# A page loop of routed experts: transposes issued ahead of the up products, three buffers of f16 halves, half of every page scaled on ScalarE

## The chip, the cores and the metric

The kernel runs on one core of a Trainium2 chip. The metric is the device time of one execution in microseconds (us). TensorE (PE) multiplies matrices, VectorE (DVE) and ScalarE (ACT) do elementwise work, GpSimd (POOL) issues indirect DMAs here, SyncE (SP) issues plain ones. Each engine takes its own instructions in the order in which they are written; engines wait for each other by semaphores.

## The reference

The input is 16 images of 64 channels by 32 by 32. A block of two binary convolutions comes first. Then every pixel is a token of 64 features, which a gate sends to 2 of 16 experts; each expert is a gated network with 128 hidden features:

```python
logits = jnp.einsum('bsd,de->bse', x, gate_w) + gate_b
probs = jax.nn.softmax(logits, axis=-1)
top_probs, top_idx = jax.lax.top_k(probs, 2)
top_probs = top_probs / jnp.sum(top_probs, axis=-1, keepdims=True)
dispatch = jnp.sum(jax.nn.one_hot(top_idx, n_experts, dtype=x.dtype) * top_probs[..., None], axis=-2)
h1 = jnp.einsum('bsd,edh->bseh', x, w1)
h2 = jnp.einsum('bsd,edh->bseh', x, w2)
hidden = jax.nn.silu(h1) * h2
expert_out = jnp.einsum('bseh,eho->bseo', hidden, w3)
return jnp.einsum('bseo,bse->bso', expert_out, dispatch)
```

The convolutions see each pixel normalized over channels, the experts see the normalized result of the convolutions, and each stage adds its input back.

## The kernel before

The program has three stages in time. A front stage does the convolutions, the gate and the routing; it writes every token as one row (its 64 features, 4 expert offsets, 4 weights, its number) into a table of pages in HBM. A page is 128 tokens that share one set of four experts, `PER_LINE = 4`. The **page stage** then runs over `PAGES = 147` pages, `BY = 4` pages to a group, 37 groups. A last stage reads the results back, transposes and stores them.

For page n the page stage does this:

- `turn_rows(g)`, once for a group: PE transposes the four pages' rows; ACT copies them to `xs` (`rows_high`), DVE writes the rounding rest (`rows_low`).
- `experts_of(n)`: PE's sequencer loads the four experts' offsets from the page into registers. It is the TENSOR_LOAD below.
- `up_product(n)`: 8 matmuls of 256 columns into `up[n % 2]`, two for each of four experts; 128 columns of an expert's 256 are its gate, 128 its value.
- `silu(n)` on ACT and `hide(n)` on DVE: `hidden = silu(gate) * weight * value`. On even pages DVE does it in four instructions, one for each expert, with the weight as a scalar. On odd pages ACT first scales the values of all four experts into `scaled`, and DVE multiplies once.
- `turn_hidden(n)`: PE transposes `hidden` into `turn[n % 2]`; `hidden_high` (ACT) and `hidden_low` (DVE) split it into two f16 halves, `hidden_hi` and `hidden_lo`, two buffers of each.
- `down_product(n)`: 8 matmuls of the halves with the experts' last weights, into a quarter of the one bank `lines`, which holds the four pages of a group.
- Once for a group: `low_copy(g)` (ACT) reads the low sums from `lines`, `add_halves(g)` (DVE) adds them to the high sums, and POOL scatters the rows to HBM.

The loop's order is written out by hand and is the same for all engines: iteration n has the up products of page n, the transposes of page n - 2, and the down products of page n - LAG, with `LAG = 4`. `low_copy` and `add_halves` stand at the head of the iteration that `last_down` names, the one after the group's last down product:

```python
last_down = {BY * g + pages_of(g) + LAG: g for g in range(GROUPS)}
```

`rows_high` and `rows_low` stand at the end of every iteration with n % 4 == 2. Since all groups share the bank `lines`, the first down product of a group waits until DVE has added up the group before:

```python
if k == 0 and g:
    pe.wait_ge(result_ready, g)
```

Of the kernel before, what the change touches and what calls it, by code (L numbers as in the profile page):

```python
# [5 lines left out]
ALU = mybir.AluOpType  # L6
# [9 lines left out]
P = 128  # L16
# [33 lines left out]
def metaformer_kernel(nc, x, w1, gamma1, beta1, mean1, var1, w2, gamma2, beta2, mean2, var2,  # L50
# [16 lines left out]
    PAYLOADS = 3  # L67
    LOADS = 8
    OUTS = 4
    LAG = 4  # L70
    TAPS = [(i, j) for i in range(KH) for j in range(KW)]
    assert C == D == 64 and 2 * C == P and HID == P and CH == 2 and E == 16 and TILES == 16

# [5 lines left out]
    with ExitStack() as ctx:  # L79
        def sb(name, shape, dt):  # L80
            return ctx.enter_context(nc.sbuf_tensor(name, shape, dt))
# [101 lines left out]
        page_in = [sb(f"page_in{i}", [P, BY, ROW], F32) for i in range(LOADS)]  # L183
        xs = [sb(f"xs{i}", [P, CW], F32R) for i in range(2)]
        act_s = [sb(f"act_s{i}", [P, CW], F32) for i in range(2)]
        scaled = sb("scaled", [P, CW], F32)
        hidden = [sb(f"hidden{i}", [P, CW], F32) for i in range(2)] + [sq[:, 0:CW]]
        hidden_hi = [sb(f"hidden_hi{i}", [P, CW], F16) for i in range(2)]
        hidden_lo = [sb(f"hidden_lo{i}", [P, CW], F16) for i in range(2)]
        low_sum = [sb(f"low_sum{i}", [P, BY, D], F32) for i in range(2)]  # L190
        result = [sb(f"result{i}", [P, BY, D], F32) for i in range(LOADS)]
        result_in = [up_w[:, 2 * q:2 * q + 2, :, :, :].rearrange("p e a m h -> p (e a m h)").bitcast(F32)
# [40 lines left out]
        page_loaded = [sem(f"page_loaded{i}") for i in range(LOADS)]  # L233
        rows_turned, xs_hi_ready, xs_ready = sem("rows_turned"), sem("xs_hi_ready"), sem("xs_ready")
        up_ready, silu_done, hidden_done = sem("up_ready"), sem("silu_done"), sem("hidden_done")
        hidden_turned, hi_done, lo_done = sem("hidden_turned"), sem("hi_done"), sem("lo_done")
        down_done, low_read, result_ready = sem("down_done"), sem("low_read"), sem("result_ready")
        returned = [sem(f"returned{i}") for i in range(LOADS)]
# [158 lines left out]
        def _(act):  # L397
# [128 lines left out]
            def silu(n):  # L526
                act.wait_ge(up_ready, n + 1)
                if n >= 2:
                    act.wait_ge(hidden_done, n - 1)
                gates = up[n % 2][:, :].rearrange("p (j m h) -> p j m h", j=PER_LINE, m=2)[:, :, 0, :]  # L530
                last = act.activation(act_s[n % 2][:, :].rearrange("p (j h) -> p j h", j=PER_LINE), gates, ACT.Silu)  # L531
# [40 lines left out]
        def _(pe):  # L572
# [193 lines left out]
            def down_product(n, experts):  # L766
                pe.wait_ge(lo_done, n + 1)
                g, k = n // BY, n % BY
                if k == 0 and g:
                    pe.wait_ge(result_ready, g)  # L770
                weights = down_w[:, :, :].rearrange("p e w -> p (e w)")
                at = k * 2 * D
                for j, e in enumerate(experts):
                    pe.matmul(lines[:, at:at + 2 * D], hidden_hi[n % 2][:, j * P:(j + 1) * P],  # L774
                              weights[:, bass.ds(e, 2 * D)], start=(j == 0), stop=False, skip_group_check=True)
                    last = pe.matmul(lines[:, at:at + D], hidden_lo[n % 2][:, j * P:(j + 1) * P],  # L776
                                     weights[:, bass.ds(e, D)], start=False, stop=(j == PER_LINE - 1),
                                     skip_group_check=True)
                last.then_inc(down_done, 1)
# [29 lines left out]
        def _(dve):  # L809
# [352 lines left out]

            def hide(n):
                g, k = n // BY, n % BY
                dve.wait_ge(silu_done, n + 1)
                if n >= 3:
                    dve.wait_ge(hidden_turned, n - 2)
                if n % 2 == 1:
                    dve.tensor_tensor(hidden[n % 3][:, :], scaled[:, :], act_s[n % 2][:, :], ALU.mult)\  # L1169
                        .then_inc(hidden_done, 1)  # L1170
                    return
                values = up[n % 2][:, :].rearrange("p (j m h) -> p j m h", j=PER_LINE, m=2)[:, :, 1, :]
                for j in range(PER_LINE):
                    at = slice(j * HID, (j + 1) * HID)
                    last = dve.scalar_tensor_tensor(  # L1175
                        out=hidden[n % 3][:, at], in0=values[:, j, :],
                        scalar=page_in[g % LOADS][:, k, AT_WEIGHT + j:AT_WEIGHT + j + 1],
                        in1=act_s[n % 2][:, at], op0=ALU.mult, op1=ALU.mult)
                last.then_inc(hidden_done, 1)

            def hidden_low(n):
                dve.wait_ge(hi_done, n + 1)
                dve.tensor_tensor(hidden_lo[n % 2][:, :], turn[n % 2][:, :], hidden_hi[n % 2][:, :], ALU.subtract)\  # L1183
                    .then_inc(lo_done, 1)

            def add_halves(g):
# [51 lines left out]
```

## Time and profile before

| | us |
|---|---|
| median of 3 runs | 737.34 (737.17 to 745.98) |
| the profiled execution | 736.43 |
| its span in the trace | 733.9 |

The span is the time from the first to the last instruction that the trace shows; 2.5 us lie around it. A PE instruction that takes its weights from a register is shown with its weight load apart (PEld). Names: `lines<-down_w,hidden_hi` is a down product, `up<-up_w,xs` an up product, `turn<-ident,hidden` a transpose, `small<-ident,page_in` a transpose of rows. The third buffer of `hidden` lies in an older tensor, so it is shown as `sq`.

### The profile page before, as it was taken

What the parts mean: (1) busy time and instruction counts of PE and PEld (TensorE: products, weight loads), DVE (VectorE), ACT (ScalarE), POOL (GpSimd) and SP (SyncE); (2) the same over time, 40 slices, a digit from 0 to 9 for tenths busy, and PEclk for the clock granted to TensorE, in tenths of its full rate; (3) what the DMA queues carried; (4) which work ended last, traced back from release to release, by engine and by line L of the source; (5) the groups of instructions that cost most, each with busy time, mean ns of one, the idle gap of its engine ahead of it and who ended that gap; (6) DMA issues with size and microseconds to landing.
All of it is one profiled execution on the core that took longest, in us unless ns stands there. A gap on an engine that the chain in (4) does not pass through costs nothing.

```text
span 733.9 us, 14022 instructions
## 1 busy us (share of the span) xinstructions
PE 546.0 (74%) x4166; PEld 450.1 (61%) x4166; DVE 473.0 (64%) x1197; ACT 366.7 (50%) x843; POOL 336.1 (46%) x336
## 2 busy tenths in 40 slices
PE   5478786858287866100799999999999999999925
PEld 3266474635164644000788888888888888888824
DVE  5248578743574748930477777777777777777725
ACT  5242324333145242000577777777777777777710
POOL 2132648473458485976034444434444444444430
PEclk9697668777575767555799999999999999999966
DMA  7911010101010000000301111111011111100029
GB/s 282 235 38 32 19 41 25 40 26 38 11 44 22 14 25 15 13 30 30 68 20 26 32 32 30 32 33 34 24 42 33 26 32 33 30 25 13 13 87 371
DMA packets 39011, 36.99 MB, mean 50 GB/s; under 512 B 26995, under 2 KB 31310, under 8 KB 38432
## 3 DMA queue, kind: packets, MB, share of 16 engines
q1 hardware_dynamic: 28992, 22.71, 11.5%
q0 software_dynamic: 8800, 9.20, 4.1%
q10 hardware_dynamic: 1152, 4.19, 1.4%
q8 instruction: 41, 0.67, 0.4%
q14 instruction: 26, 0.21, 0.1%
HBM read 16.95 MB, written 19.75 MB: 50 GB/s over the span
## 4 chain that ended last, share of the span: by engine, by line
PE 41%; POOL 20%; issue 15%; ACT 9%; DVE 8%; DMA 5%; SPq 1%; POOLq 0%; DVEq 0%; ACTq 0%
POOL pages L348 12%; PE up L751 10%; PE turn L762 9%; PE up L753 8%; POOL rstd L369 5%; ACT scaled L537 5%; PE lines L774 4%; ACT act_s L531 2%; PE up L616 2%; DVE hidden L1169 2%; PE up L602 2%; DMA pages<-up_w 2%; PE lines L776 2%; PE turn L640 2%; PE small L630 2%
## 5 line engine op out<-in xcount | busy, mean ns | idle before, releaser
L390 POOL DMA_INDIRECT results<-result,page_in x147 | 144.5, 983 | 218.0 <-DVE result L1192 182.8
L751 PE MATMUL up<-up_w,xs 128*128 x588 | 167.0, 313 | 2.0 <-DVE xs L1160 2.0
L753 PE MATMUL up<-up_w,xs 128*128 x588 | 153.3, 288 | 0.0
L348 POOL DMA_INDIRECT pages<-payload,slot_int x128 | 128.8, 1006 | 37.4 <-issue 37.4
L751 PEld LDWEIGHTS up<-up_w,xs 128*128 128x128 f32 x588 | 112.0, 190 | 7.9 <-issue 2.6
L531 ACT ACTIVATE act_s<-up 128x512 f32<-128x512 f32 x147 | 89.1, 606 | 49.0 <-PE up L753 47.6
L753 PEld LDWEIGHTS up<-up_w,xs 128*128 128x128 f32 x588 | 112.0, 191 | 0.2
L546 ACT ACTIVATE hidden_hi<-turn 128x512 f16<-128x512 f32 x147 | 90.0, 612 | 33.6 <-PE lines L776 30.5
L1183 DVE TENSOR_TENSOR hidden_lo<-turn,hidden_hi 128x512 f16<-128x512 f32 x147 | 101.0, 687 | 2.7 <-ACT hidden_hi L546 0.8
L369 POOL TENSOR_TENSOR rstd<-var_eps,minus_half 128x16 f32<-128x16 f32 x16 | 47.5, 2970 | 103.2 <-ACT var_eps L428 84.5
L537 ACT ACTIVATE scaled<-up,page_in 128x128 f32<-128x128 f32 x292 | 82.8, 374 | 0.0
L774 PE MATMUL lines<-down_w,hidden_hi 128*128 x588 | 73.6, 222 | 2.7 <-DVE hidden_lo L1183 0.9
L762 PE MATMUL turn<-ident,hidden 128*128 128x128 f32 x392 | 61.3, 279 | 11.1 <-issue 4.3
L776 PE MATMUL lines<-down_w,hidden_lo 128*128 x588 | 69.4, 193 | 0.0
L1169 DVE TENSOR_TENSOR hidden<-scaled,act_s 128x512 f32<-128x512 f32 x49 | 33.9, 693 | 53.6 <-ACT scaled L537 53.6
L616 PE MATMUL up<-sign,conv_w 128*128 128x512 bf16 x192 | 61.9, 488 | 6.0 <-ACT sign L410 4.8
L774 PEld LDWEIGHTS lines<-down_w,hidden_hi 128*128 128x128 f16 x588 | 54.4, 97 | 11.3 <-issue 11.0
L1175 DVE SCALAR_TENSOR_TENSOR hidden<-up,page_in,act_s 128x128 f32<-128x128 f32 x196 | 55.0, 344 | 3.5 <-ACT act_s L531 2.9
L762 PEld LDWEIGHTS turn<-ident,hidden 128*128 128x128 f32 x392 | 41.2, 141 | 25.1 <-issue 17.5
L776 PEld LDWEIGHTS lines<-down_w,hidden_lo 128*128 128x128 f16 x588 | 53.4, 98 | 1.2
L957 DVE TENSOR_TENSOR x_ln<-turn,xc 128x512 f32<-128x512 f32 x16 | 11.1, 692 | 64.8 <-PE turn L640 64.8
L732 PE MATMUL small<-ident,page_in 128*64 128x128 f32 x147 | 22.9, 280 | 36.6 <-DMA page_in<-pages 36.6
(183 smaller groups left out, 853.9 us busy)
## 6 DMA issues: line engine op xcount, KB each, us to landing
pages<-up_w SPq DMA_DIRECT2D x4, 1406.0 KB, 9.9
page_in<-pages SPq DMA_DIRECT2D x36, 152.0 KB, 2.4
x_in<-in_x SPq DMA_DIRECT2D x8, 512.0 KB, 3.5
up_w<-results SPq DMA_DIRECT2D x8, 512.0 KB, 7.0
out<-up_raw ACTq DMA_DIRECT2D x8, 512.0 KB, 5.4
results<-result,page_in POOLq DMA_INDIRECT x147, 2.2
up_raw<-in_L_ffn_w SPq DMA_DIRECT2D x4, 512.0 KB, 14.4
pages<-payload,slot_int POOLq DMA_INDIRECT x128, 2.2
```

What stands on the lines that cost most here:

```text
L348: pool.indirect_dma_start(out=pages, out_offset=bass.IndirectOffsetOnAxis(ap=slot_int[q % PAYLOADS][:, t:t + 1], axis=0), in_=payload[q % ...
L369: pool.tensor_tensor(rstd[:, n, :], var_eps[:, n, :], minus_half[:, :], ALU.pow)\
L390: pool.indirect_dma_start(out=results, out_offset=bass.IndirectOffsetOnAxis(ap=page_in[g % LOADS][:, k, AT_TOKEN:AT_TOKEN + 1].bitcast(U32 ...
L531: last = act.activation(act_s[n % 2][:, :].rearrange("p (j h) -> p j h", j=PER_LINE), gates, ACT.Silu)
L537: last = act.activation(scaled[:, j * HID:(j + 1) * HID], up[1][:, (2 * j + 1) * HID:(2 * j + 2) * HID], ACT.Copy, scale=page_in[g % LOADS ...
L546: act.activation(hidden_hi[n % 2][:, :], turn[n % 2][:, :], ACT.Copy).then_inc(hi_done, 1)
L751: pe.matmul(target, xs[g % 2][:, k * P:(k + 1) * P], weights[:, bass.ds(e * 4, 2 * HID)], start=True, stop=False)
L753: last = pe.matmul(target, xs[g % 2][:, k * P:(k + 1) * P], weights[:, bass.ds(e * 4 + 2 * HID, 2 * HID)], start=False, stop=True)
L762: last = pe.transpose(turn[n % 2][:, j * P:(j + 1) * P], hidden[n % 3][:, j * P:(j + 1) * P], ident[:, :])
L774: pe.matmul(lines[:, at:at + 2 * D], hidden_hi[n % 2][:, j * P:(j + 1) * P], weights[:, bass.ds(e, 2 * D)], start=(j == 0), stop=False, sk ...
L776: last = pe.matmul(lines[:, at:at + D], hidden_lo[n % 2][:, j * P:(j + 1) * P], weights[:, bass.ds(e, D)], start=False, stop=(j == PER_LIN ...
L1183: dve.tensor_tensor(hidden_lo[n % 2][:, :], turn[n % 2][:, :], hidden_hi[n % 2][:, :], ALU.subtract)\
```

## The change

On PE, iteration n now has the transposes of page n - 2 first, then the up products of page n, then the down products of page n - 3 (`LAG = 3`), then the row transposes and the load of offsets. The f16 halves have three buffers, and `hidden_high` and `hidden_low` take page n - 2 where they took page n - 3. On every page ACT scales the values of two experts (`SCALED = 2`) into one of two buffers; DVE does the other two with two scalar instructions and then multiplies the scaled two in one instruction of 256 columns. The wait for silu and the wait for scaling are two semaphores. New buffers lie in tensors that the front stage has done with.

```diff
-    LAG = 4
+    LAG = 3
+    SCALED = 2
...
-        scaled = sb("scaled", [P, CW], F32)
+        scaled = [sq[:, CW:HW], branch1[:, CW:HW]]
...
-        hidden_hi = [sb(f"hidden_hi{i}", [P, CW], F16) for i in range(2)]
-        hidden_lo = [sb(f"hidden_lo{i}", [P, CW], F16) for i in range(2)]
+        late = branch1[:, 0:CW].bitcast(F16)
+        hidden_hi = [sb(f"hidden_hi{i}", [P, CW], F16) for i in range(2)] + [late[:, 0:CW]]
+        hidden_lo = [sb(f"hidden_lo{i}", [P, CW], F16) for i in range(2)] + [late[:, CW:2 * CW]]
...
-                if n % 2 == 1:
-                    g, k = n // BY, n % BY
-                    if n >= 3:
-                        act.wait_ge(hidden_done, n - 1)
-                    for j in range(PER_LINE):
-                        last = act.activation(scaled[:, j * HID:(j + 1) * HID],
-                                              up[1][:, (2 * j + 1) * HID:(2 * j + 2) * HID], ACT.Copy,
-                                              scale=page_in[g % LOADS][:, k, AT_WEIGHT + j:AT_WEIGHT + j + 1])
-                last.then_inc(silu_done, 1)
+                act.activation(act_s[n % 2][:, :].rearrange("p (j h) -> p j h", j=PER_LINE), gates, ACT.Silu)\
+                    .then_inc(silu_done, 1)
+                g, k = n // BY, n % BY
+                for j in range(SCALED):
+                    last = act.activation(scaled[n % 2][:, j * HID:(j + 1) * HID],
+                                          up[n % 2][:, (2 * j + 1) * HID:(2 * j + 2) * HID], ACT.Copy,
+                                          scale=page_in[g % LOADS][:, k, AT_WEIGHT + j:AT_WEIGHT + j + 1])
+                last.then_inc(scaled_done, 1)
...
-                if n >= 2:
-                    act.wait_ge(down_done, n - 1)
-                act.activation(hidden_hi[n % 2][:, :], turn[n % 2][:, :], ACT.Copy).then_inc(hi_done, 1)
+                if n >= 3:
+                    act.wait_ge(down_done, n - 2)
+                act.activation(hidden_hi[n % 3][:, :], turn[n % 2][:, :], ACT.Copy).then_inc(hi_done, 1)
...
-                if 0 <= n - 3 < PAGES:
-                    hidden_high(n - 3)
+                if 0 <= n - 2 < PAGES:
+                    hidden_high(n - 2)
...
             for n in range(PAGES + LAG):
+                if 0 <= n - 2 < PAGES:
+                    turn_hidden(n - 2)
                 if n < PAGES:
                     up_product(n, experts[n])
+                if 0 <= n - LAG < PAGES:
+                    down_product(n - LAG, experts.pop(n - LAG))
                 if n % BY == 1 and n // BY + 1 < GROUPS:
                     turn_rows(n // BY + 1)
                 if n + 1 < PAGES:
                     experts[n + 1] = experts_of(n + 1)
-                if 0 <= n - 2 < PAGES:
-                    turn_hidden(n - 2)
-                if 0 <= n - LAG < PAGES:
-                    down_product(n - LAG, experts.pop(n - LAG))
...
-                if n % 2 == 1:
-                    dve.tensor_tensor(hidden[n % 3][:, :], scaled[:, :], act_s[n % 2][:, :], ALU.mult)\
-                        .then_inc(hidden_done, 1)
-                    return
                 values = up[n % 2][:, :].rearrange("p (j m h) -> p j m h", j=PER_LINE, m=2)[:, :, 1, :]
-                for j in range(PER_LINE):
+                dve.wait_ge(silu_done, n + 1)
+                for j in range(SCALED, PER_LINE):
...
+                dve.wait_ge(scaled_done, n + 1)
+                dve.tensor_tensor(hidden[n % 3][:, 0:SCALED * HID], scaled[n % 2][:, 0:SCALED * HID],
+                                  act_s[n % 2][:, 0:SCALED * HID], ALU.mult).then_inc(hidden_done, 1)
...
-                if 0 <= n - 3 < PAGES:
-                    hidden_low(n - 3)
+                if 0 <= n - 2 < PAGES:
+                    hidden_low(n - 2)
```

How the instructions stand at the places that matter, before and after. An ISA row is the weight load of a matmul whose operand comes from a register.

On DVE before, around the sum of a group: `rows_low` is L1160, `add_halves` L1192, `hidden_low` L1183, `hide` L1175 and L1169.

```order
L1175 SCALAR_TENSOR_TENSOR sq<-up0,page_in3,act_s0 128x128 x3
L1160 TENSOR_TENSOR xs0<-small,xs0 64x512 [waits xs_hi_ready]
L1183 TENSOR_TENSOR hidden_lo0<-turn0,hidden_hi0 128x512 [waits hi_done]
L1169 TENSOR_TENSOR hidden0<-scaled,act_s1 128x512 [waits hidden_turned,silu_done]
L1192 TENSOR_TENSOR result2<-lines,low_sum0 128x256 [waits low_read]
L1183 TENSOR_TENSOR hidden_lo1<-turn1,hidden_hi1 128x512 [waits hi_done]
```

A page's work stands between `rows_low` and `add_halves`. On DVE after, the same place (`rows_low` is L1161, `add_halves` L1191, `hidden_low` L1182, `hide` L1172 and L1177):

```order
L1172 SCALAR_TENSOR_TENSOR sq<-up0,page_in3,act_s0 128x128 [waits silu_done,hidden_turned]
L1172 SCALAR_TENSOR_TENSOR sq<-up0,page_in3,act_s0 128x128
L1177 TENSOR_TENSOR sq<-sq,act_s0 128x256 [waits scaled_done]
L1161 TENSOR_TENSOR xs0<-small,xs0 64x512 [waits xs_hi_ready]
L1191 TENSOR_TENSOR result2<-lines,low_sum0 128x256 [waits low_read]
L1182 TENSOR_TENSOR hidden_lo1<-turn1,hidden_hi1 128x512 [waits hi_done]
```

`rows_low` and `add_halves` now stand next to each other, both behind the `hide` of the group's third page. On ACT before, around `low_copy` (L554; `rows_high` is L524, `hidden_high` L546):

```order
L531 ACTIVATE act_s0<-up0 128x512 [waits hidden_done,up_ready]
L524 ACTIVATE xs0<-small 64x512 [waits up_ready,rows_turned]
L546 ACTIVATE hidden_hi0<-turn0 128x512 [waits down_done,hidden_turned]
L531 ACTIVATE act_s1<-up1 128x512 [waits hidden_done,up_ready]
L537 ACTIVATE scaled<-up1,page_in3 128x128 [waits hidden_done]
L537 ACTIVATE scaled<-up1,page_in3 128x128 x3
L554 ACTIVATE low_sum0<-lines 128x256 [waits result_ready,down_done]
```

ACT too had a page's work between the two. On ACT after (`low_copy` is L555, `rows_high` L527):

```order
L534 ACTIVATE act_s0<-up0 128x512 [waits hidden_done,up_ready]
L538 ACTIVATE sq<-up0,page_in3 128x128 x2
L527 ACTIVATE xs0<-small 64x512 [waits up_ready,rows_turned]
L555 ACTIVATE low_sum0<-lines 128x256 [waits result_ready,down_done]
L547 ACTIVATE hidden_hi1<-turn1 128x512 [waits down_done,hidden_turned]
```

`low_copy` follows `rows_high` at once. On PE before, at a group's first down product, from the last up product on:

```order
L753 MATMUL up0<-up_w,xs0 128x256
L737 TENSOR_LOAD page_in6
L762 MATMUL turn0<-ident,hidden1 128x128 [waits lo_done,hidden_done]
L762 MATMUL turn0<-ident,hidden1 128x128 x3
L774 ISA [waits result_ready,lo_done]
L774 MATMUL lines<-down_w,hidden_hi0 128x128
L776 MATMUL lines<-down_w,hidden_lo0 128x64
```

The load of offsets and the transposes stood between the up products and the down products. On PE after, the end of the up products and a group's first down product:

```order
L754 ISA
L754 MATMUL up1<-up_w,xs1 128x256
L775 ISA [waits result_ready,lo_done]
L775 MATMUL lines<-down_w,branch1 128x128
L777 MATMUL lines<-down_w,branch1 128x64
```

The down products now follow the up products directly; the load and the transposes stand behind the down products, so all of them are queued behind the wait for `result_ready`.

## Rows read from the trace of the kernel before

**Rows 1.** The page's parts 1 and 5: busy us, count; busy us, mean ns | idle.

```profile
PE 546.0 (74%) x4166; PEld 450.1 (61%) x4166; DVE 473.0 (64%) x1197; ACT 366.7 (50%) x843; POOL 336.1 (46%) x336
...
L537 ACT ACTIVATE scaled<-up,page_in 128x128 f32<-128x128 f32 x292 | 82.8, 374 | 0.0
```

**Rows 2.** Busy time by stretch: stretch, PE, PEld, DVE, ACT, POOL, granted clock, DMA.

```profile
400.00:680.00 280.00, 264.41 (x2500) 234.74 (x2500) 211.89 (x479) 215.64 (x535) 117.92 (x120) 1.00 0.12 30
```

**Rows 3.** Who waited for whom, 400 to 680 us: us in total, times, longest.

```profile
DVE hidden L1169 <- ACT scaled L537: 43.8, 40, 1.7
...
ACT hidden_hi L546 <- PE lines L776: 24.7, 30, 0.9
PEld turn L762 <- issue: 21.2, 63, 0.5
PEld lines L774 <- issue: 8.4, 30, 0.4
```

**Rows 4.** Timeline, PE over one page: start us, us, instruction.

```profile
500.01 0.36 PE L751 MATMUL up<-up_w,xs 128*128 x1
...
500.94 0.29 PE L753 MATMUL up<-up_w,xs 128*128 x1
...
501.46 0.63 PE L762 MATMUL turn<-ident,hidden 128*128 128x128 f32 x4 [0.23 <-issue]
...
501.92 0.22 PE L774 MATMUL lines<-down_w,hidden_hi 128*128 x1
...
502.23 0.19 PE L776 MATMUL lines<-down_w,hidden_lo 128*128 x1
...
502.26 0.36 PE L751 MATMUL up<-up_w,xs 128*128 x1
```

**Rows 5.** Timeline, all engines, from that page to a group's first down product.

```profile
501.27 0.60 ACT L531 ACTIVATE act_s<-up 128x512 f32<-128x512 f32 x1 [0.40 <-PE up L753]
...
501.76 1.14 ACT L537 ACTIVATE scaled<-up,page_in 128x128 f32<-128x128 f32 x4
...
502.76 0.41 ACT L554 ACTIVATE low_sum<-lines 128x256 f32<-128x256 f32 x1
...
502.93 0.69 DVE L1169 TENSOR_TENSOR hidden<-scaled,act_s 128x512 f32<-128x512 f32 x1 [0.63 <-ACT scaled L537]
...
503.18 0.28 PE L753 MATMUL up<-up_w,xs 128*128 x1
...
503.54 0.42 DVE L1192 TENSOR_TENSOR result<-lines,low_sum 128x256 f32<-128x256 f32 x1
...
503.60 0.63 PE L762 MATMUL turn<-ident,sq 128*128 128x128 f32 x4
503.87 0.68 DVE L1183 TENSOR_TENSOR hidden_lo<-turn,hidden_hi 128x512 f16<-128x512 f32 x1
504.24 0.23 PE L774 MATMUL lines<-down_w,hidden_hi 128*128 x1
...
504.65 0.19 PE L776 MATMUL lines<-down_w,hidden_lo 128*128 x1
...
504.82 0.38 PE L751 MATMUL up<-up_w,xs 128*128 x1
```

**Rows 6.** Timeline: first up products of two next pages; two scalar instructions on DVE.

```profile
507.16 0.36 PE L751 MATMUL up<-up_w,xs 128*128 x1
...
509.40 0.36 PE L751 MATMUL up<-up_w,xs 128*128 x1
...
513.87 0.60 DVE L1175 SCALAR_TENSOR_TENSOR sq<-up,page_in,act_s 128x128 f32<-128x128 f32 x2
```

**Rows 7.** Timeline, the stage's start: the two halves of `xs`.

```profile
351.23 0.59 ACT L524 ACTIVATE xs<-small 64x512 fp32r<-64x512 f32 x1 [42.61 <-PE small L732]
351.86 0.68 DVE L1160 TENSOR_TENSOR xs<-small,xs 64x512 fp32r<-64x512 f32 x1 [31.61 <-ACT xs L524]
```

**Rows 8.** One line's instructions, 400 to 680 us: duration ns least/median/most.

```profile
L737 PEldq TENSOR_LOAD <-page_in x119: 327/331/335, 402.4 to 679.6; - x119
```

More of the change, by code:

```diff
@@ L235, in metaformer_kernel @@
         up_ready, silu_done, hidden_done = sem("up_ready"), sem("silu_done"), sem("hidden_done")
+        scaled_done = sem("scaled_done")
         hidden_turned, hi_done, lo_done = sem("hidden_turned"), sem("hi_done"), sem("lo_done")
@@ L530, in silu @@
                 gates = up[n % 2][:, :].rearrange("p (j m h) -> p j m h", j=PER_LINE, m=2)[:, :, 0, :]
-                last = act.activation(act_s[n % 2][:, :].rearrange("p (j h) -> p j h", j=PER_LINE), gates, ACT.Silu)
-                if n % 2 == 1:
-                    g, k = n // BY, n % BY
-                    if n >= 3:
-                        act.wait_ge(hidden_done, n - 1)
-                    for j in range(PER_LINE):
-                        last = act.activation(scaled[:, j * HID:(j + 1) * HID],
-                                              up[1][:, (2 * j + 1) * HID:(2 * j + 2) * HID], ACT.Copy,
-                                              scale=page_in[g % LOADS][:, k, AT_WEIGHT + j:AT_WEIGHT + j + 1])
-                last.then_inc(silu_done, 1)
+                act.activation(act_s[n % 2][:, :].rearrange("p (j h) -> p j h", j=PER_LINE), gates, ACT.Silu)\
[6 more added lines that the diff above has]
+                last.then_inc(scaled_done, 1)
             def hidden_high(n):
                 act.wait_ge(hidden_turned, n + 1)
-                if n >= 2:
-                    act.wait_ge(down_done, n - 1)
-                act.activation(hidden_hi[n % 2][:, :], turn[n % 2][:, :], ACT.Copy).then_inc(hi_done, 1)
+                if n >= 3:
+                    act.wait_ge(down_done, n - 2)
+                act.activation(hidden_hi[n % 3][:, :], turn[n % 2][:, :], ACT.Copy).then_inc(hi_done, 1)
             def low_copy(g):
@@ L773, in down_product @@
                 for j, e in enumerate(experts):
-                    pe.matmul(lines[:, at:at + 2 * D], hidden_hi[n % 2][:, j * P:(j + 1) * P],
+                    pe.matmul(lines[:, at:at + 2 * D], hidden_hi[n % 3][:, j * P:(j + 1) * P],
                               weights[:, bass.ds(e, 2 * D)], start=(j == 0), stop=False, skip_group_check=True)
-                    last = pe.matmul(lines[:, at:at + D], hidden_lo[n % 2][:, j * P:(j + 1) * P],
+                    last = pe.matmul(lines[:, at:at + D], hidden_lo[n % 3][:, j * P:(j + 1) * P],
                                      weights[:, bass.ds(e, D)], start=False, stop=(j == PER_LINE - 1),
@@ L1164, in hide @@
                 g, k = n // BY, n % BY
-                dve.wait_ge(silu_done, n + 1)
                 if n >= 3:
                     dve.wait_ge(hidden_turned, n - 2)
-                if n % 2 == 1:
-                    dve.tensor_tensor(hidden[n % 3][:, :], scaled[:, :], act_s[n % 2][:, :], ALU.mult)\
-                        .then_inc(hidden_done, 1)
-                    return
                 values = up[n % 2][:, :].rearrange("p (j m h) -> p j m h", j=PER_LINE, m=2)[:, :, 1, :]
-                for j in range(PER_LINE):
+                dve.wait_ge(silu_done, n + 1)
+                for j in range(SCALED, PER_LINE):
                     at = slice(j * HID, (j + 1) * HID)
-                    last = dve.scalar_tensor_tensor(
+                    dve.scalar_tensor_tensor(
                         out=hidden[n % 3][:, at], in0=values[:, j, :],
@@ L1178, in hide @@
                         in1=act_s[n % 2][:, at], op0=ALU.mult, op1=ALU.mult)
-                last.then_inc(hidden_done, 1)
+                dve.wait_ge(scaled_done, n + 1)
+                dve.tensor_tensor(hidden[n % 3][:, 0:SCALED * HID], scaled[n % 2][:, 0:SCALED * HID],
+                                  act_s[n % 2][:, 0:SCALED * HID], ALU.mult).then_inc(hidden_done, 1)
             def hidden_low(n):
                 dve.wait_ge(hi_done, n + 1)
-                dve.tensor_tensor(hidden_lo[n % 2][:, :], turn[n % 2][:, :], hidden_hi[n % 2][:, :], ALU.subtract)\
+                dve.tensor_tensor(hidden_lo[n % 3][:, :], turn[n % 2][:, :], hidden_hi[n % 3][:, :], ALU.subtract)\
                     .then_inc(lo_done, 1)
```

## The prediction

> **What bounds the kernel now.** I read the page first, then the stretches, the waits, and last the timeline. Over the whole span PE is the busiest engine, at 74% [rows 1]. Between 400 and 680 us, in the middle of the page stage, PE is busy 264.41 of 280 us, DVE 211.89 and ACT 215.64, at a granted clock of 1.00 [rows 2]. So PE is the engine to watch, and DVE and ACT have a quarter of their time free. The change touches nothing outside the page stage, so the sum is made for that stage alone.
>
> The waits tell what PE's idle time is. PEld waits 21.2 us ahead of the transposes and 8.4 us ahead of the down products, both on "issue", that is, on nothing that the profile shows [rows 3]. DVE waits for the scaling 43.8 us and ACT for the down products 24.7 us [rows 3], but these engines have slack. PE does not wait for the slow odd pages: the transposes at 503.60 start before the DVE product of 502.93 ends at 503.62 [rows 5]; they are a page older. So the half-and-half scaling and the third buffer take away waits that PE does not feel.
>
> In the timeline a page goes: up products 500.01 to 500.94 (first to last start, 0.93), 0.52 to the transposes, 0.46 to the down products, 0.31 to the last of them, 0.03 to the next page [rows 4], in all 2.25 us. The 0.52 holds the load of offsets in PE's sequencer, 331 ns in the median [rows 8]; on the next page the same gap is 503.18 to 503.60, 0.42 [rows 5]. Take 0.47.
>
> The 8.4 us ahead of the down products come 30 times, once for a group [rows 3]: this is the wait for `result_ready`. Its chain is in rows 5. ACT scales until 502.90, starts `low_copy` at 502.76, DVE multiplies from 502.93, adds from 503.54 to 503.96, and PE starts the down products at 504.24, 0.28 later. Without the wait they would have started 0.46 behind the transposes of 503.60, at 504.06. So it costs some 0.2 us here, and the down products behind it are slow too (504.24 to 504.65, 0.41). Four pages take 500.01 to 509.40, 9.39 us: 2.25, 2.56 with this wait, 2.34 with the row transposes (504.82 to 507.16), and 2.24 [rows 4 to 6].
>
> **The change part by part.** *DVE's and ACT's work.* ACT scales 2 x 147 = 294 blocks where it scaled 292 [rows 1]: no cost. On DVE two scalar instructions take 0.60 [rows 6], so four took at most 1.20; for the product of 256 columns I take the 0.42 of the sum, which has 256 columns too, and the product of 512 took 0.69 [rows 5]. Two pages took at most 1.20 + 0.69 = 1.89 and will take 2 x (0.60 + 0.42) = 2.04: 0.08 or more a page, of the 0.5 that DVE has free (a quarter of 2.3). The price is zero as long as PE is the bound, and with a DVE that bound it would be 147 x 0.1 = 15 us.
>
> *Three buffers and LAG = 3.* ACT's wait for the down products goes; it was not on PE's path. Price zero.
>
> *The new order on PE.* A page has the same matmuls, the same load and the same waits. What is gained in one place is lost in another: the load's gap now lies between the down products and the transposes. With the values above: transposes to up products 0.46, up products 0.93, then between 0.03 (as from down to up) and 0.13 (the spacing of up products, 0.93 / 7), down products 0.31, gap 0.47: 2.20 to 2.30. I take 2.23 for a plain page, and 2.34 for the page with row transposes, as before. The bounds: if the sequencer gets ahead under the transposes and hides the whole load, the gap falls from 0.47 to the 0.13 of a plain spacing, and a page takes 1.9; if it is never ahead, the down products take 0.41 and the page 2.4.
>
> *The sum of a group.* This is the part that decides. `LAG = 3` moves `low_copy` and `add_halves` to the head of iteration 4g + 3, directly behind `rows_high` and `rows_low`, which end iteration 4g + 2. Before, a page's work lay between the two. And PE now waits for the sum sooner after the up products. Call U the first up product of iteration 4g + 2, and follow the chain to the first down product of iteration 4g + 3:
>
> - U to silu: 500.01 to 501.27, 1.26; silu to scaling: 501.27 to 501.76, 0.49 [rows 4, 5].
> - Four scalings take 1.14 [rows 5] and one alone 0.37 [rows 1], so each further one adds 0.26. Two end at U + 1.75 + 0.63 = U + 2.38, and ACT's next instruction starts 0.14 ahead of that, as at 502.76 before 502.90: `rows_high` at U + 2.24.
> - `rows_high` takes 0.59, and `rows_low` starts 0.04 behind its end and takes 0.68 [rows 7]: U + 2.87 to U + 3.55. DVE is free for it: two scalar instructions from U + 1.89 and a product of 0.42 behind the scaling end at about U + 2.84.
> - `low_copy` (0.41) runs on ACT beside `rows_low` and is hidden: it ends at U + 3.2.
> - `add_halves` starts 0.09 ahead of the end of the instruction before it (503.87 against 503.96), takes 0.42, and PE follows 0.28 later: U + 3.46, U + 3.88, **U + 4.16** [rows 5].
>
> Without the wait these down products would start a page and the up products later, U + 2.23 + 0.93 + 0.1 = U + 3.26. So PE stands still for 0.9 us in every group where it stood for 0.2. Behind the waiting down products stand, in PE's own queue, the load, the transposes of page 4g + 2 and the up products of page 4g + 4; nobody can pass. From the first down product on: 0.41 to the last, as at 504.24, 0.47 for the load's gap, 0.46 to the up products: 1.34.
>
> So four pages take 4.16 + 1.34 (two pages) + 2.23 + 2.34 = 10.07 us where they took 9.39: 0.68 more. It happens in 35 of the 37 groups: the first has no group before it, and the last has no row transposes in front of it. 35 x 0.68 = 23.8 us. The profiled execution took 736.43 us, 733.9 of it the span; what lies around the span stays, so the changed one should take 736.4 + 23.8 = **760 us**. That execution lies 0.9 below the median of 737.34, which is within the rounding of the terms. About 2%, some 15 us, is what a measurement of this kernel tells from no change.
>
> The bounds of this case: the two plain pages of a group 0.2 dearer each give 35 x 0.4 = 14 more, 774; 0.15 cheaper each and the chain 0.05 shorter give 12 less, 748.
>
> **The rivals.** *No change: the sequencer gets ahead.* Under the transposes, which PE starts first now, the sequencer could run ahead far enough to hide the load on the two plain pages: 0.34 x 2 = 0.68 less in four pages, exactly the price of the wait: 736; with half of it, 748. For it: PE has 0.46 of transposes to work on while the sequencer goes on. Against it: the gap ahead of the transposes, with 8 up products to work on, was 0.42 to 0.52, more than the load's own 0.33.
> The Trainium skill, "TensorE: Matmul & The Clock Gate", gives PE a queue 64 instructions deep in its table of specifications. By that, a page's instructions would all fit in, the load would be hidden in either order, and the sum would be this rival's. This case's trace disagrees, with its 0.47 at plain pages.
>
> *Faster: the load is hidden everywhere.* If a page is as short as its matmuls, 0.46 + 0.93 + 0.13 + 0.31 + 0.13 = 1.96, and the load behind the waiting down products is hidden as well, four pages take 4.16 + 1.0 + 1.96 + 2.07 = 9.19, 0.20 less than before: 736.4 - 36 x 0.20 = 729. If besides the sum of a group comes 0.5 earlier than my chain has it, they take 8.69, and the time is 711. For it speaks that DVE and ACT have a quarter of their time free; against it, that both take their instructions in order, and that the order puts the group's instructions in one row, behind a page's.
>
> *Slower still: the halves get in each other's way.* ACT and DVE now read the same page's `up` at the same time. If they had to take turns, DVE's 0.5 for two blocks would come behind ACT's, and the chain to the sum would be 4.67 long: 35 x 0.5 = 18 more, 778. For it: the rows show no such pair on one page. Against it: `low_copy` reads `lines` on ACT until 503.17, beside DVE's product, and both have their usual lengths [rows 5].
>
> **How the numbers follow.** The forecast has 0.65, no change 0.17, faster 0.10, the halves in each other's way 0.05, and 0.03 stays for what I don't see. The range takes in the forecast's bounds, the upper half of the no-change case and no more: 740 to 775. Faster by over 2% (below 722.6) gets 0.09. Within 2% (up to 752.1): the no-change case, 0.17, and the forecast's low end, 0.06, make 0.23. Slower gets the rest, 0.68.
>
> **What would show it.** In the waits after: PE's down products waiting for DVE's sum about once a group with some 0.9 us each, more than 30 us in all in 280. In the timeline: `xs`, then `result`, next to each other on DVE, and the down products 0.3 behind. The first up products of four pages about 10.1 us apart, the plain pages still at 2.2; POOL's scatters and the front stage as before. The prediction is wrong if the first down product of a group starts less than 3.6 us behind U, or if a plain page falls under 2.0 us: then the load was hidden, and the order on PE was worth more than I give it.

## The result, and the profile after

The changed kernel takes 760.89 us in the median of ten executions (756.02 to 771.12), the kernel before 737.7; the ratio is 1.0278, with a 95% interval of 1.023 to 1.0325. Some executions of either kernel are in a slower state and are left out of the ratio, so it is a little below the quotient of the medians. The forecast was 760, slower. The profiled execution of the changed kernel took 756.21 us, 753.7 of it the span.

Where the time is can be told more exactly from the traces than from the totals, since the front stage varies by some microseconds between executions. The first line below is of the kernel before, the second of the changed one: the first matmul of each pair of up products, with its first and last start in us. The page stage takes 343.2 us before and 366.5 after, 23.3 more.

```profile
L751 PE MATMUL up<-up_w,xs x588: 274/287/574, 352.7 to 695.9; 128*128 x196
```

```profile
L752 PE MATMUL up<-up_w,xs x588: 276/282/574, 350.0 to 716.5; 128*128 x196
```

The front stage ended 2.7 us earlier in this execution, and the rest comes to 0.8 less, so its total is only 19.8 above the 736.43 of before.

One line of DVE tells the pace: `add_halves` runs once for four pages. Before (first line), 30 of them between 400 and 680 us start from 400.1 to 672.7, so 29 spacings of 9.40; after, 28 start from 407.9 to 679.4, 27 spacings of 10.06.

```profile
L1192 DVE TENSOR_TENSOR result<-lines,low_sum x30: 416/418/421, 400.1 to 672.7; 128x256 f32<-128x256 f32 x30
```

```profile
L1191 DVE TENSOR_TENSOR result<-lines,low_sum x28: 425/425/426, 407.9 to 679.4; 128x256 f32<-128x256 f32 x28
```

The stretch from 400 to 680 us of the changed kernel answers to [rows 2]: PE is busy 235.40 us where it was 264.41, at the same granted clock of 1.00. Nobody else took the time; DVE and ACT are less busy too.

```profile
400.00:680.00 280.00, 235.40 (x2341) 210.93 (x2339) 207.60 (x501) 205.93 (x504) 109.28 (x112) 1.00 0.12 29
```

The waits of the same stretch answer to [rows 3] (engine, line, whom it waited for: us in total, times, longest). PE's down products now wait for DVE's sum, 27 times, 23.5 us in all. The wait of ACT for PE's down products no longer stands in the list, nor does DVE's for the scaling.

```profile
PEld lines L775 <- issue: 28.8, 27, 1.1
...
PE lines L775 <- DVE result L1191: 23.5, 27, 0.9
```

The timeline of one group shows the chain link by link, from the first up product of iteration 4g + 2 (start us, us, instruction).

```profile
504.77 0.36 PE L752 MATMUL up<-up_w,xs 128*128 x1
...
506.00 0.60 ACT L534 ACTIVATE act_s<-up 128x512 f32<-128x512 f32 x1 [0.35 <-PE up L754]
...
506.50 0.62 ACT L538 ACTIVATE sq<-up,page_in 128x128 f32<-128x128 f32 x2
...
507.00 0.58 ACT L527 ACTIVATE xs<-small 64x512 fp32r<-64x512 f32 x1
...
507.23 0.42 DVE L1177 TENSOR_TENSOR sq<-sq,act_s 128x256 f32<-128x256 f32 x1
...
507.47 0.37 ACT L555 ACTIVATE low_sum<-lines 128x256 f32<-128x256 f32 x1
...
507.67 0.68 DVE L1161 TENSOR_TENSOR xs<-small,xs 64x512 fp32r<-64x512 f32 x1
...
508.39 0.42 DVE L1191 TENSOR_TENSOR result<-lines,low_sum 128x256 f32<-128x256 f32 x1
...
509.06 0.23 PE L775 MATMUL lines<-down_w,hidden_hi 128*128 x1 [0.87 <-DVE result L1191]
...
509.95 0.63 PE L763 MATMUL turn<-ident,sq 128*128 128x128 f32 x4 [0.27 <-issue]
...
510.34 0.36 PE L752 MATMUL up<-up_w,xs 128*128 x1
```

On DVE `xs` and `result` stand next to each other; PE follows the sum 0.25 later, having stood idle for 0.87. From the up product of 504.77 to the down product of 509.06 it is 4.29 us, and 1.28 from there to the next up product.

### The profile page after: what moved, and what is told of

Read it like the earlier page. It is cut to its first block, busy times and chain, and to the rows that moved or that the text cites. A ratio compares the mean times of both kernels' runs of the same rounds, so it can differ in the third digit from the quotient of the medians.

```text
span 753.7 us, 14095 instructions
## 1 busy us (share of the span) xinstructions
PE 527.3 (70%) x4166; PEld 437.6 (58%) x4166; DVE 485.5 (64%) x1269; ACT 370.9 (49%) x845; POOL 336.8 (45%) x336
## 4 chain that ended last, share of the span: by engine, by line
PE 34%; DVE 19%; POOL 18%; issue 15%; ACT 7%; DMA 4%; SPq 1%; DVEq 0%; POOLq 0%
POOL pages L351 11%; PE turn L763 9%; PE up L752 5%; PE up L754 5%; POOL rstd L372 5%; PE lines L775 4%; DVE xs L1161 3%; ACT act_s L534 3%; PE up L603 2%; PE small L733 2%; DVE hidden_lo L1182 2%; DVE result L1191 2%; DVE hidden L1172 2%; DMA pages<-up_w 2%; PE turn L641 2%
## 5 line engine op out<-in xcount | busy, mean ns | idle before, releaser
L752 PE MATMUL up<-up_w,xs 128*128 x588 | 160.6, 304 | 1.6 <-DVE xs L1161 1.6
L754 PE MATMUL up<-up_w,xs 128*128 x588 | 148.0, 284 | 0.0
L1182 DVE TENSOR_TENSOR hidden_lo<-turn,hidden_hi 128x512 f16<-128x512 f32 x98 | 67.6, 689 | 37.8 <-ACT hidden_hi L547 37.7
L547 ACT ACTIVATE hidden_hi<-turn 128x512 f16<-128x512 f32 x98 | 58.4, 596 | 39.5 <-PE turn L763 37.4
L1172 DVE SCALAR_TENSOR_TENSOR hidden<-up,page_in,act_s 128x128 f32<-128x128 f32 x196 | 59.6, 346 | 27.2 <-ACT act_s L534 27.1
L775 PE MATMUL lines<-down_w,hidden_hi 128*128 x392 | 51.9, 225 | 21.4 <-DVE result L1191 21.4
L775 PEld LDWEIGHTS lines<-down_w,hidden_hi 128*128 128x128 f16 x392 | 35.0, 97 | 30.4 <-issue 26.2
L777 PE MATMUL lines<-down_w,hidden_lo 128*128 x392 | 48.2, 193 | 0.0
L1161 DVE TENSOR_TENSOR xs<-small,xs 64x512 fp32r<-64x512 f32 (+1 forms) x37 | 25.2, 681 | 33.1 <-ACT xs L527 32.0
L1182 DVE TENSOR_TENSOR branch<-turn,branch 128x512 f16<-128x512 f32 x49 | 33.8, 689 | 18.9 <-ACT branch L547 18.9
L538 ACT ACTIVATE sq<-up,page_in 128x128 f32<-128x128 f32 x148 | 45.9, 366 | 0.0
```

The source lines that it names most:

```text
L547: act.activation(hidden_hi[n % 3][:, :], turn[n % 2][:, :], ACT.Copy).then_inc(hi_done, 1)
L752: pe.matmul(target, xs[g % 2][:, k * P:(k + 1) * P], weights[:, bass.ds(e * 4, 2 * HID)], start=True, stop=False)
L754: last = pe.matmul(target, xs[g % 2][:, k * P:(k + 1) * P], weights[:, bass.ds(e * 4 + 2 * HID, 2 * HID)], start=False, stop=True)
L775: pe.matmul(lines[:, at:at + 2 * D], hidden_hi[n % 3][:, j * P:(j + 1) * P], weights[:, bass.ds(e, 2 * D)], start=(j == 0), stop=False, sk ...
L1172: dve.scalar_tensor_tensor(out=hidden[n % 3][:, at], in0=values[:, j, :], scalar=page_in[g % LOADS][:, k, AT_WEIGHT + j:AT_WEIGHT + j + 1] ...
L1182: dve.tensor_tensor(hidden_lo[n % 3][:, :], turn[n % 2][:, :], hidden_hi[n % 3][:, :], ALU.subtract)\
```

## The experiments

The theory is that of the prediction: the sum of a group, queued behind the row halves, holds PE. Two rivals were set against it for the runs: A, that the new order on PE costs the time, and B, that the scaling of two blocks on every page does. In the ratios below the kernel before is 1; it was run again beside the experiments and took 740.17 us in the median beside e1 to e4 and 738.09 beside e5 to e8.

**e1: the sum ahead of the row halves.**

```diff
-                if n in last_down:
-                    low_copy(last_down[n])
                 if 0 <= n - 2 < PAGES:
                     hidden_high(n - 2)
                 if n < PAGES:
                     silu(n)
+                if n + 1 in last_down:
+                    low_copy(last_down[n + 1])
```

The same was done on DVE with `add_halves`. What was expected:

> The changed kernel, but low_copy and add_halves stand ahead of rows_high and rows_low at the end of iteration 4g + 2, not behind them. Theory (the group's sum, queued behind the row halves, holds PE): the chain from the first up product of iteration 4g + 2 to the group's first down product falls from 4.3 to about 3.5 us, four pages from 10.05 to 9.3, so about 27 us less than the changed kernel: 729 to 736 us. Rival A (the order on PE costs the time, with the load's gap ahead of the transposes): no change, 756 to 762. Rival B (scaling two blocks on every page costs it): no change, 756 to 762.

It took 732.18 us, ratio 0.9891 (0.9814 to 0.9968). First the pace, then one group of its timeline:

```profile
L1191 DVE TENSOR_TENSOR result<-lines,low_sum x30: 416/418/420, 405.0 to 672.6; 128x256 f32<-128x256 f32 x30
```

```profile
503.68 0.36 PE L752 MATMUL up<-up_w,xs 128*128 x1
...
505.90 0.40 ACT L555 ACTIVATE low_sum<-lines 128x256 f32<-128x256 f32 x1
...
506.46 0.42 DVE L1191 TENSOR_TENSOR result<-lines,low_sum 128x256 f32<-128x256 f32 x1
...
506.91 0.69 DVE L1161 TENSOR_TENSOR xs<-small,xs 64x512 fp32r<-64x512 f32 x1
...
507.12 0.23 PE L775 MATMUL lines<-down_w,hidden_hi 128*128 x1
```

Four pages take 9.23 us and the chain 3.44 in this group (503.68 to 507.12). The time lies in the theory's range. Two instructions, one on each of two engines, in another place give back all that the change cost; PE's instructions are the same as in the changed kernel. Both rivals expected no change. A part of the wait is left: PE starts its down products 0.24 behind the sum (506.46 + 0.42 = 506.88, then 507.12).

**e2: LAG = 4.**

```diff
-    LAG = 3
+    LAG = 4
```

> The changed kernel with LAG = 4, so that the sum of a group stands at the head of iteration 4g + 4, a page's work behind the row halves; the order on PE within an iteration, the three buffers and the scaling stay. Theory: the wait shrinks to some 0.3 us a group, 729 to 736 us. Rival A (order on PE): 756 to 762. Rival B (scaling): 756 to 762.

It took 739.18 us, ratio 1.0006 (0.9966 to 1.0046): against both rivals, but 3 us above the theory's range.

```profile
L1191 DVE TENSOR_TENSOR result<-lines,low_sum x29: 416/419/422, 408.8 to 671.7; 128x256 f32<-128x256 f32 x29
```

```profile
502.67 0.42 DVE L1191 TENSOR_TENSOR result<-lines,low_sum 128x256 f32<-128x256 f32 x1
503.33 0.23 PE L775 MATMUL lines<-down_w,hidden_hi 128*128 x1 [0.19 <-DVE result L1191]
...
503.70 0.23 PE L775 MATMUL lines<-down_w,hidden_hi 128*128 x1
```

Four pages take 9.39 us. The wait is short here, but what I left out when I wrote 729 to 736 is the price behind it: after a wait the four pairs of down products stand 0.12 apart (503.33 to 503.70), as in [rows 5], where a plain page has them 0.08 to 0.1 apart, and the load and the transposes follow later by that much.

**e3: the sum one instruction later on DVE.** A dose in the other direction.

```diff
-                if n in last_down:
-                    add_halves(last_down[n])
                 if 0 <= n - 2 < PAGES:
                     hidden_low(n - 2)
+                if n in last_down:
+                    add_halves(last_down[n])
```

> The changed kernel with add_halves moved one instruction back on DVE, behind hidden_low of iteration 4g + 3, nothing else. Theory: DVE's sum ends about 0.66 us later, and PE's first down product of a group with it; 35 groups make 20 to 24 us more than the changed kernel: 778 to 785. Rivals A and B (the wait is not what costs): the same 756 to 762.

It took 797.51 us, ratio 1.0783 (1.07 to 1.0867): slower, as only the theory had it, but by 37 us more than the changed kernel, not by 20 to 24. The surplus is in TensorE's clock. The six stretches in the first rows below are six groups of four pages each, one after another, and the stretch behind them is a part of the second group; the numbers at the end are the granted clock, the DMA share and GB/s.

```profile
389.60:400.30 10.70, 8.51 (x87) 7.67 (x86) 7.49 (x19) 7.39 (x19) 3.93 (x4) 1.00 0.09 20
400.30:412.00 11.70, 9.73 (x87) 9.07 (x86) 7.30 (x18) 7.21 (x19) 3.93 (x4) 0.85 0.12 29
412.00:423.50 11.50, 9.33 (x88) 8.78 (x86) 7.47 (x20) 7.23 (x19) 3.93 (x4) 0.85 0.10 25
423.50:434.00 10.50, 8.12 (x87) 7.40 (x85) 7.49 (x20) 7.36 (x19) 3.93 (x4) 1.00 0.10 24
434.00:444.70 10.70, 8.53 (x88) 7.64 (x86) 7.51 (x20) 7.43 (x19) 3.93 (x4) 1.00 0.12 30
444.70:456.40 11.70, 9.76 (x87) 9.06 (x85) 7.35 (x18) 7.30 (x19) 3.98 (x4) 0.85 0.11 24
```

```profile
408.00:409.00 1.00, 1.00 (x12) 1.00 (x10) 0.32 (x2) 0.95 (x3) 0.69 (x2) 0.50 0.11 33
```

A group at a clock of 1.00 takes 10.5 to 10.7 us, 0.45 to 0.65 above the 10.06 of the changed kernel: the dose, 0.6. A group at 0.85, that is, partly at 1.2 GHz (0.50, as from 408 to 409 us) and partly at 2.4, takes 1 us more. Over the window the pace is 11.10:

```profile
L1191 DVE TENSOR_TENSOR result<-lines,low_sum x25: 414/415/415, 404.5 to 671.0; 128x256 f32<-128x256 f32 x25
```

So of its 1.04 us a group above the changed kernel, some 0.6 is the later sum and 0.45 the clock; times 35 that is 21 and 16, and 37 was measured. The expectation had the wait and its dose, and nothing of the clock.

**e4: the kernel before with the new scaling alone.** In `hide` and `silu` the changed kernel's text, in all else the kernel before: LAG = 4, two buffers, the old order on PE.

```diff
-        scaled = sb("scaled", [P, CW], F32)
+        scaled = [sq[:, CW:HW], branch1[:, CW:HW]]
...
-                for j in range(PER_LINE):
+                dve.wait_ge(silu_done, n + 1)
+                for j in range(SCALED, PER_LINE):
```

> The kernel before with one part of the change alone: two blocks scaled on ScalarE on every page. Order on PE, LAG = 4 and two buffers of f16 halves stay. Theory: the scaling itself costs nothing on PE's path; the sum of a group comes 0.7 us earlier on odd pages, since four scalings are no longer ahead of it, so the wait of 0.2 us and the slow down products behind it go: 0.2 to 0.35 us a group, 725 to 731 us. Rival B (the scaling costs DVE 0.08 us or more on every page and that is felt): 740 to 755.

It took 723.24 us, ratio 0.9773 (0.9695 to 0.9851), a little better than expected, and 9.03 us for four pages:

```profile
L1190 DVE TENSOR_TENSOR result<-lines,low_sum x31: 415/418/420, 402.9 to 673.8; 128x256 f32<-128x256 f32 x31
```

The wait for the sum isn't among its waits any more, and the timeline shows why: the sum ends at 502.65 (502.23 + 0.42), and the down products start 0.69 later.

```profile
501.53 0.37 PE L751 MATMUL up<-up_w,xs 128*128 x1
...
502.23 0.42 DVE L1190 TENSOR_TENSOR result<-lines,low_sum 128x256 f32<-128x256 f32 x1
...
503.34 0.22 PE L774 MATMUL lines<-down_w,hidden_hi 128*128 x1
...
503.72 0.38 PE L751 MATMUL up<-up_w,xs 128*128 x1
```

The page with the sum takes 2.19 us here (501.53 to 503.72) where it took 2.56 (502.26 to 504.82, [rows 4, 5]), and the two pages behind it take 2.39 and 2.25 for 2.34 and 2.24: the gain of 0.37 a group lies in this one page. Rival B falls in the old order: this part of the change by itself makes the kernel faster, by 13 us from the pace (0.37 in each of 36 groups) and by 17 from the ratio, whose interval goes from 11 to 23.

**e5: the sum inside the page's work.** All of the change, with `low_copy` between silu and the scaling and `add_halves` between the scalar instructions and the product of `hide`.

```diff
+                if sums is not None:
+                    low_copy(sums)
                 g, k = n // BY, n % BY
                 for j in range(SCALED):
...
+                if sums is not None:
+                    add_halves(sums)
                 dve.wait_ge(scaled_done, n + 1)
```

> The changed kernel with low_copy between silu and the scaling of iteration 4g + 2, and add_halves between the scalar instructions and the product of hide there; order on PE, LAG = 3, three buffers and scaling stay. Theory: the sum comes at about 3.1 us behind the iteration's first up product, before PE asks for it, so the wait is gone: four pages 8.85 to 8.95 us (9.23 with the sums behind hide), 718 to 725 us. Rival A (the order on PE has a cost of its own beside the wait): it stays above the kernel before with the new scaling alone (723 us, four pages 9.03): 728 or more.

It took 722.38 us, ratio 0.9778 (0.9708 to 0.9849). First the pace, then one group of the timeline, from the first up product of iteration 4g + 2 on:

```profile
L1195 DVE TENSOR_TENSOR result<-lines,low_sum x31: 412/415/417, 405.9 to 676.2; 128x256 f32<-128x256 f32 x31
```

```profile
502.47 0.36 PE L754 MATMUL up<-up_w,xs 128*128 x1
...
504.25 0.38 ACT L557 ACTIVATE low_sum<-lines 128x256 f32<-128x256 f32 x1
...
504.79 0.36 PE L754 MATMUL up<-up_w,xs 128*128 x1
504.99 0.42 DVE L1195 TENSOR_TENSOR result<-lines,low_sum 128x256 f32<-128x256 f32 x1
...
505.81 0.23 PE L777 MATMUL lines<-down_w,hidden_hi 128*128 x1
```

The sum ends at 505.41, and PE reaches its down products at 505.81, 1.02 behind the first up product of that iteration (504.79) and 0.40 behind the sum: no wait. The time lies in the theory's range and below rival A's 728. Four pages take 9.01 us, a little more than the 8.85 to 8.95 expected, and the same as the 9.03 of e4: without the wait, the new order on PE with LAG = 3 and three buffers costs nothing and brings nothing.

**e6: the load of offsets between the transposes and the up products**, else as e5.

```diff
                 if 0 <= n - 2 < PAGES:
                     turn_hidden(n - 2)
+                if n + 1 < PAGES:
+                    experts[n + 1] = experts_of(n + 1)
                 if n < PAGES:
                     up_product(n, experts[n])
...
-                if n + 1 < PAGES:
-                    experts[n + 1] = experts_of(n + 1)
```

> The same as e5_sums_inside, with the load of offsets between the transposes and the up products. Theory (PE's sequencer, not the place of the load, sets a page's 2.2 us): the same time within 6 us. Rival (the load is hidden when PE has transposes to work on): a page falls to about 1.9 us, 680 to 695 us.

It took 726.15 us, ratio 0.9827 (0.9742 to 0.9912): within 6 us, and 9.05 us for four pages.

```profile
L1195 DVE TENSOR_TENSOR result<-lines,low_sum x31: 412/415/416, 399.6 to 671.2; 128x256 f32<-128x256 f32 x31
```

Behind PE's transposes the load makes four pages no shorter, so the rival falls.

**e7: one load of eight offsets for two pages**, else as e5.

```diff
+                m = min(2, PAGES - n)
...
-                    page_in[g % LOADS][0:1, k, AT_OFFSET:AT_OFFSET + PER_LINE].bitcast(I32),
+                    page_in[g % LOADS][0:1, k:k + m, AT_OFFSET:AT_OFFSET + PER_LINE].bitcast(I32),
```

> The same as e5_sums_inside, with one load of eight offsets for two pages, 74 loads instead of 147. Theory (each load stands in PE's sequencer for its 0.33 us and some 0.06 around it, and nothing hides it): if a load of eight takes no longer than one of four, 0.19 us a page less, 23 to 30 us less than e5_sums_inside; if it takes twice as long, no change. Rival (the load costs nothing, PE's matmuls set the pace): no change although the load is not longer.

It took 725.84 us, ratio 0.9853 (0.975 to 0.9956): no gain on e5. The row of its load gives most of the reason (duration ns least/median/most): a load of eight takes 612 ns, one of four 331 [rows 8].

```profile
L741 PEldq TENSOR_LOAD <-page_in x62: 608/612/616, 400.4 to 677.0; - x62
```

The expectation had this branch, so the total doesn't tell the theory from the rival. The timeline does, since every other page has no load ahead of its transposes:

```profile
501.46 0.36 PE L755 MATMUL up<-up_w,xs 128*128 x1
...
502.87 0.63 PE L766 MATMUL turn<-ident,hidden 128*128 128x128 f32 x4
...
503.26 0.37 PE L755 MATMUL up<-up_w,xs 128*128 x1
...
508.27 0.41 DVE L1201 TENSOR_TENSOR result<-lines,low_sum 128x256 f32<-128x256 f32 x1
...
508.93 0.23 PE L778 MATMUL lines<-down_w,hidden_hi 128*128 x1
```

The transposes follow the last down product (502.81) by 0.06, and the page takes 1.80 us (501.46 to 503.26) where a plain page takes 2.2. If PE's matmuls set the pace, as the rival has it, this page would not be shorter. And behind such a short page PE comes to its down products before the sum: they start 0.25 behind it (508.27 + 0.41 = 508.68, then 508.93), as in e1, while in e5 they started 0.40 behind it. So some of what the joined load saves is lost at the sum again.

**e8: two loads for each page**, else as e5; each gives two of the four experts.

```diff
-                    experts[n + 1] = experts_of(n + 1)
+                    experts[n + 1] = (*experts_of(n + 1)[:2], *experts_of(n + 1)[2:])
```

> The same as e5_sums_inside, with two loads for each page, of which one gives the first two experts' offsets and the other the last two's. Theory (the load is serial in PE's sequencer): 146 x 0.33 to 0.39 us more, 48 to 57 us above e5_sums_inside. Rival (a queue of instructions deep enough hides the load): no change.

It took 775.72 us, ratio 1.0517 (1.0437 to 1.0597), 53 us above e5, and 10.53 us for four pages, 1.52 more: 0.38 for each added load, which itself takes 329 ns.

```profile
L1195 DVE TENSOR_TENSOR result<-lines,low_sum x27: 414/415/417, 401.7 to 675.6; 128x256 f32<-128x256 f32 x27
```

```profile
L740 PEldq TENSOR_LOAD <-page_in x213: 327/329/339, 400.5 to 679.7; - x107
```

This is the size that the gap ahead of the transposes has (0.47, less the 0.1 that matmuls stand apart anyway). The second load is paid in full: nothing on PE covers it.

## Why the prediction was right

**The place.** The step that decided was the sum of a group: `LAG = 3` puts `low_copy` and `add_halves` directly behind the row halves. e1 changes that place alone and takes 29 us off the changed kernel's 760.89; e3 moves the sum the other way and adds the dose, beside what the clock adds; e2 moves it by the lag and takes 22 off; in e5 the sum comes before PE asks for it, and 39 are off. The wait stands in the profile after with the 0.9 us a group that the prediction had: 0.87 in the group shown, 23.5 us in 27 groups. The prediction's sign of "more than 30 us in all in 280" did not come, and it does not follow from its own numbers: 28 groups of 0.9 us make 25.

**The terms.** Four pages were to take 10.07 us and take 10.06; the stage was to take 23.8 more and takes 23.3. The sum holds better than its terms. The chain was to be 4.16 and is 4.29. The links on ACT are right to 0.03 (silu at U + 1.26, measured 1.23; `rows_high` at U + 2.24, measured 2.23). `rows_low` starts 0.03 later than forecast, at U + 2.90, and 0.09 behind the end of `rows_high`, not 0.04: DVE's product of `hide` ends at 507.65 (U + 2.88, forecast 2.84), after `rows_high` has ended at 507.58, so this link lies on DVE and not on ACT. PE follows the sum by 0.25 for 0.28. The link that was mis-sized is "`add_halves` starts 0.09 ahead of the end of the instruction before it": it starts 0.04 behind it (507.67 + 0.68 = 508.35, then 508.39). I had taken the overlap from `hidden_low` behind `add_halves`, whereas what counts here is the instruction behind `rows_low`; that was to be read in the trace of before, where `hidden_low` starts 0.03 behind its end:

```profile
510.28 0.69 DVE L1160 TENSOR_TENSOR xs<-small,xs 64x512 fp32r<-64x512 f32 x1
...
511.00 0.69 DVE L1183 TENSOR_TENSOR hidden_lo<-turn,hidden_hi 128x512 f16<-128x512 f32 x1
```

Against this 0.13 stand 0.06 less behind the down products (1.28 for 1.34) and a plain page of 2.12 for 2.23 (first up products at 500.29 and 502.41 in the trace after); the page with the row transposes takes 2.36 for 2.34 (502.41 to 504.77). That these errors cancel to 0.01 in four pages is luck; that the wait is there and has its size is not.

**The parts priced at zero.** The prediction gave the scaling and the three buffers no price as long as PE is the bound. No run takes either of them alone out of the changed kernel, but e4 shows that the scaling is worth some 13 us where the order is the old one: in the chain to the sum stand two scalings for four and a product of 256 columns for one of 512, and with that go the 0.2 us of wait and the slow down products behind it. So this term, put at nothing because PE was the bound, was wrong by itself. I had seen that wait and its price in [rows 5], and did not ask what each part of the change alone would do to it.

From the paces of the runs the change comes apart like this, in us for four pages: 9.40 before; 9.03 with the scaling (e4); 9.39 when the order on PE and the third buffers are added at LAG = 4 (e2), since the down products now come sooner after the up products and meet the sum again; 10.06 with LAG = 3 as well. With the sum out of the way all of it takes 9.01 (e5).

**The rivals.** "The sequencer gets ahead" and "the load is hidden everywhere" fall with e6, e7 and e8: four pages take as long with the load behind the transposes, a page without a load takes 1.80 us for 2.2, and a second load costs its 0.33 us and 0.05 more. The queue of 64 that the Trainium skill gives for PE ("TensorE: Matmul & The Clock Gate", the table of specifications) did not make the time of these rivals: the load cost 0.38 in e8. Whether the queue is that deep, no run here shows. "The halves get in each other's way" falls too: on ACT two scalings take 0.62 and on DVE two scalar instructions beside them 0.61, as long as in the kernel before. (That rival's price had 0.5 for the two on DVE, where [rows 6] has 0.60.)

**What stays open.** A plain page's 2.2 us are the 1.80 of a page without a load (e7) and some 0.4 for the load; what sets the 1.80 was not tried. The page with the row transposes takes only 2.36, 0.13 to 0.24 above the plain pages of the same group; whether a part of the load is covered there was not tried either. That the order on PE is worth nothing is shown together with LAG = 3 and the third buffers, not for each by itself, and no run has LAG = 3 with the old order on PE.

The fastest versions are e4 (0.9773) and e5 (0.9778), which can't be told apart; both are clearly faster than the kernel before, but whether by 2% or less their intervals leave open. The first is the smaller change.

## What to carry to other kernels

When a loop's lag changes, look at every instruction whose place is worked out from it, once-a-group ones above all: they can come to stand behind another once-a-group instruction, and the engine that waits for them is hit although no engine is full. Write out the chain from a fixed point of one iteration to the waiting instruction and compare it with the time at which that instruction would be reached anyway; the difference, times the groups, is the price. And price each part of a change against the waits that are there, also when it looks as if it only made a slack engine faster.

## What the runs showed of the hardware

A load of values from SBUF into PE's registers takes longer with their number: 331 ns for four, 612 for eight (e7). Joining two loads saves 50 of 662 ns, and a second load for each page adds 0.38 us to the page (e8).

TensorE's granted clock fell in a stage in which PE never paused for as long as 2 us. In e3 PE stands idle ahead of the first down product of a group for 1.7 us in the mean (42.1 us in 25 groups) and 1.9 at most, and pairs of groups at a granted clock of 1.00 take turns with pairs at a mean of 0.85. In the changed kernel, with pauses of 0.87 in the same loop, the clock is 1.00 from 360 to 716 us. In e8 PE is idle for as large a part of the time as in those groups of e3 that run at 1.00 (busy 220.92 of 280 us there, 8.51 of 10.70 here), but waits 0.9 at most at one time, and its clock is 1.00 from 400 to 680 us. Two lines of e3:

```profile
405.20 0.23 PE L775 MATMUL lines<-down_w,hidden_hi 128*128 x1 [1.45 <-DVE result L1191]
```

```profile
428.36 0.23 PE L775 MATMUL lines<-down_w,hidden_hi 128*128 x1 [1.92 <-DVE result L1191]
```

Behind the first of these pauses the clock fell to 1.2 GHz, as the stretch from 408 to 409 us has it; behind the second, a longer one, it stayed at 1.00. So the length of one pause does not tell when it falls, and what does was not tried. That the pauses are the cause is argued from this: e3 differs from the changed kernel in the place of the sum alone. Here the longer pauses cost 0.45 us a group in clock on top of their 0.6.
